# Local attention: order of the value matmuls, of one exponential and of the scaling of probabilities

## The diff under test

Three things change places in the slots of `s2`; no operation is added, removed or resized.

- On PE, `turn_p(o, 2)` comes ahead of `values(o, 1)`, `turn_p(o, 3)` and `values(o, 2)` come behind the projection of q, and `values(o, 3)` behind `scores(2)`. The order of a slot was: values 1, turn 2, scores 0, values 2, turn 3, project q, values 3, scores 2, project k. It is now: turn 2, values 1, scores 0, project q, turn 3, values 2, scores 2, values 3, project k. `values(m, 0)` stays at the end of the slot.
- On ACT, `softmax(1)` comes ahead of the copy of the heads' output to `oT`.
- On DVE and POOL, the reciprocals, the mask and maximum of pair 3, the sum of squares and the scaling of pairs 1 and 3 change places with their neighbours.

```diff
--- before.py
+++ after.py
@@ -557,22 +557,22 @@
                     pe.wait_ge(s2_qT, ordinal(*m, done=1) + L)
                     turn_qk(m, INNER, s2_kps)
                 if valid(*o):
+                    turn_p(o, 2)
                     values(o, 1)
-                    turn_p(o, 2)
                 if valid(*m):
                     scores(0)
-                if valid(*o):
-                    values(o, 2)
-                    turn_p(o, 3)
                 if valid(*n):
                     pe.wait_ge(s2_hT_ok, ordinal(*n, done=1) + L)
                     if not first:
                         pe.wait_ge(s2_rot, ordinal(*n) + L)
                     project(bank[0], 0, s2_q)
                 if valid(*o):
-                    values(o, 3)
+                    turn_p(o, 3)
+                    values(o, 2)
                 if valid(*m):
                     scores(2)
+                if valid(*o):
+                    values(o, 3)
                 if valid(*n):
                     project(bank[1], INNER, s2_k)
                 if valid(*m):
@@ -903,11 +903,11 @@
                     keep_p(3)
                 if valid(*m):
                     softmax(0)
+                    softmax(1)
                 if valid(*o):
                     act.wait_ge(s2_o, ordinal(*o, done=1) + L)
                     act.copy(oT, bank[7].rearrange("p (k n) -> p k n", k=4)).then_inc(s2_oT, 1)
                 if valid(*m):
-                    softmax(1)
                     softmax(2)
                 if valid(*n):
                     act.wait_ge(s2_k, ordinal(*n, done=1) + L)
@@ -1157,10 +1157,10 @@
                     inverse(0)
                     masked(2)
                     maximum(2)
+                    masked(3)
                     inverse(1)
-                    masked(3)
+                    maximum(3)
                     keep_p(0)
-                    maximum(3)
                     inverse(2)
                 if valid(*o):
                     a, b = o
@@ -1168,6 +1168,8 @@
                     dve.tensor_tensor(F1[:, a, b], bank[3][:, 0:D], F0[:, a, b], ALU.add).then_inc(s2_f, 1)
                 if valid(*n):
                     dve.wait_ge(s2_sq, ordinal(t, s, done=1) + L)
+                    dve.tensor_reduce(hss[:, s % 2], sq.rearrange("p (h d) -> p h d", d=DH), AX_X,
+                                      ALU.add).then_inc(s2_ss, 1)
                     if not (isinstance(t, int) and t == 0 and s < 2):
                         dve.wait_ge(s2_kps, ordinal(t, s, 2, done=1) + L)
                     dve.tensor_tensor(qkA[:, s % 2].rearrange("p (j h d) -> p j h d", j=2, d=DH),
@@ -1176,8 +1178,6 @@
                 if valid(*m):
                     inverse(3)
                 if valid(*n):
-                    dve.tensor_reduce(hss[:, s % 2], sq.rearrange("p (h d) -> p h d", d=DH), AX_X,
-                                      ALU.add).then_inc(s2_ss, 1)
                     dve.wait_ge(s2_ss, ordinal(t, s, done=1) + L)
                     src = banks[:, 0:2].rearrange("p j (h two d) -> p j h two d", two=2, d=DH // 2)
                     dst = qkB.rearrange("p (j h two d) -> p j h two d", j=2, two=2, d=DH // 2)
@@ -1582,14 +1582,13 @@
                 L = l * (B * T)
                 n, d, m = (t, s), back(t, s, 1), back(t, s, 2)
 
-                def normalised(p):
-                    pool.wait_ge(s2_rc, ordinal(*m, per=4, done=p + 1) + L * 4)
+                def normalised(u, p):
+                    pool.wait_ge(s2_rc, ordinal(*u, per=4, done=p + 1) + L * 4)
                     pool.tensor_tensor(pr[:, p], pr[:, p], rsm[:, p].unsqueeze(2).broadcast_to([P, 2, 2 * P]),
                                        ALU.mult).then_inc(s2_nm, 1)
 
                 if valid(*m):
-                    normalised(0)
-                    normalised(1)
+                    normalised(m, 0)
                 if valid(*d):
                     a, b = d
                     pool.wait_ge(s2_rn, ordinal(a, b, per=2, done=2) + 2 * L)
@@ -1598,13 +1597,16 @@
                     pool.tensor_tensor(qk, qk, hrn[:, b % 2].unsqueeze(2).broadcast_to([P, 2 * HEADS, DH]),
                                        ALU.mult).then_inc(s2_qk, 1)
                 if valid(*m):
-                    normalised(2)
-                    normalised(3)
+                    normalised(m, 1)
+                    normalised(m, 2)
                 if valid(*n):
                     hold(pool, s2_ss, ordinal(t, s, done=1) + L, held)
                     pool.tensor_scalar(hrn[:, s % 2], hss[:, s % 2], 1e-24, None, ALU.max).then_inc(s2_rn, 1)
                     pool.wait_ge(s2_rn, ordinal(t, s, per=2, done=1) + 2 * L)
                     pool.tensor_tensor(hrn[:, s % 2], hrn[:, s % 2], mhalf[:], ALU.pow).then_inc(s2_rn, 1)
+                if valid(*m):
+                    normalised(m, 3)
+                if valid(*n):
                     pool.wait_ge(s2_rot, ordinal(t, s, done=1) + L)
                     pool.tensor_tensor(qkA[:, s % 2], qkA[:, s % 2], qkB, ALU.add).then_inc(s2_add, 1)
 
```

## The computation

```python
qkv = shift_token(x) @ wqkv
q, k = rotary_xpos(l2norm(q) * qs, l2norm(k) * ksc)
sim = einsum('bhwid,bhwjd->bhwij', bq * 8.0, look_around(bk))     # 128 x 256 a head and window
attn = softmax(where(mask, -max, sim))
out = einsum('bhwij,bhwjd->bhwid', attn, look_around(bv))         # 128 x 64 a head and window
x = x + out @ wo
```

## Where the time went without the edit

| what | value |
|---|---|
| time, median of 3 runs | 2570.97 us (2569.46 to 2570.98) |
| the profiled execution's own time | 2569.45 us |
| its span in the trace | 2567.6 us |
| PE busy | 2380.0 us, 93% |
| DVE busy | 1727.0 us, 67% |
| POOL busy | 1582.3 us, 62% |
| ACT busy | 1023.0 us, 40% |
| granted TensorE clock, mean | 0.969 of full speed |
| within the local attention, 650 to 700 us: PE / DVE / POOL / ACT busy | 50.00 / 36.81 / 39.69 / 28.69 us of 50.00, granted clock 1.00 |
| the chain that ended last, by engine | PE 66%, DVE 11%, POOL 9%, issue 9%, DMA 3% |

### One profiled run, no edit

One profiled execution on the slowest core, in us unless ns is written; L12 is line 12 of the kernel. 1 busy time (PEld: TensorE's weight loads), 2 busy tenths in 40 slices (PEclk: granted clock), 3 DMA queues, 4 the chain that ended last, 5 costly groups with the idle time before them and its releaser, 6 DMA issues.

```text
span 2567.6 us, 36585 instructions
## 1 busy us (share of the span) xinstructions
PE 2380.0 (93%) x10980; PEld 1464.6 (57%) x10980; DVE 1727.0 (67%) x3209; ACT 1023.0 (40%) x2701; POOL 1582.3 (62%) x1351
## 2 busy tenths in 40 slices
PE   7998999999987999999999988998889998669998
PEld 3554566666654555566666654555545554346665
DVE  5887677777733332677777733334488998978886
ACT  4765555655531111555655531112422222122322
POOL 4775777777731111777777731113399989857774
PEclk9999999999988999999999989999999999879999
DMA  4100000000010011000000010010000000000000
GB/s 148 38 0 10 11 9 10 8 8 10 6 59 24 29 32 51 11 9 10 8 8 10 6 34 24 29 32 4 1 1 1 1 1 36 1 1 17 16 16 17
DMA packets 53247, 47.98 MB, mean 19 GB/s; under 512 B 5864, under 2 KB 50608, under 8 KB 52400
## 3 DMA queue, kind: packets, MB, share of 16 engines
q1 hardware_dynamic: 53168, 47.03, 5.8%
HBM read 23.64 MB, written 6.55 MB: 12 GB/s over the span
## 4 chain that ended last, share of the span: by engine, by line
PE 66%; DVE 11%; POOL 9%; issue 9%; DMA 3%; ACT 1%; SPq 0%; POOLq 0%; DVEq 0%; ACTq 0%
PE bank L540 13%; PE bank L613 11%; PE bank L623 6%; PE bank L533 6%; PE bank L513 5%; PE bank L523 5%; PE bank L583 4%; PE bank L685 3%; POOL arena L1693 3%; PE bank L462 3%; DVE arena L1338 2%; PE bank L545 2%; PE bank L494 2%; DVE arena L302 2%; DMA arena<-F 1%
## 5 line engine op out<-in xcount | busy, mean ns | idle before, releaser
L1587 POOL TENSOR_TENSOR arena<-arena 128x512 f32<-128x512 f32 x256 | 266.3, 1041 | 194.6 <-DVE arena L1145 194.6
L540 PE MATMUL bank<-arena 128*128 128x512 f32 x768 | 374.6, 613 | 5.1 <-DVE arena L1186 4.2
L613 PE MATMUL bank<-arena 128*128 128x512 f32 (+1 forms) x704 | 322.6, 603 | 1.0 <-DVE F L1168 1.0
L879 ACT ACTIVATE arena<-arena 128x256 f32<-128x256 f32 x512 | 256.0, 502 | 88.0 <-DVE arena L1140 87.1
L1134 DVE TENSOR_TENSOR arena<-bank,arena 128x512 f32<-128x512 f32 x256 | 175.1, 684 | 129.1 <-PE bank L513 129.1
L1255 DVE SCALAR_TENSOR_TENSOR arena<-bank,arena 128x512 f32<-128x512 f32 x96 | 71.7, 748 | 253.5 <-ACT arena L943 253.5
L943 ACT ACTIVATE arena<-bank,arena 128x512 f32<-128x512 f32 x96 | 65.9, 687 | 430.2 <-PE bank L613 430.2
L314 POOL TENSOR_TENSOR arena<-arena,F 128x2048 f32<-128x2048 f32 x47 | 191.4, 4087 | 51.7 <-ACT F L976 42.9
L613 PEld LDWEIGHTS bank<-arena 128*128 128x128 f32 (+1 forms) x704 | 133.6, 192 | 145.2 <-issue 138.9
L540 PEld LDWEIGHTS bank<-arena 128*128 128x128 f32 x768 | 138.7, 194 | 130.6 <-issue 125.9
L623 PE MATMUL bank<-arena 128*128 128x256 f32 (+1 forms) x768 | 185.3, 386 | 22.7 <-DVE arena L1255 22.7
(11 more groups left out here) (178 smaller groups left out, 4956.7 us busy)
## 6 DMA issues: line engine op xcount, KB each, us to landing
X<-in_x SPq DMA_DIRECT2D x8, 512.0 KB, 3.9
arena<-F SPq DMA_DIRECT2D x64, 64.0 KB
arena<-F SPq DMA_DIRECT2D x16, 256.0 KB
out<-X SPq DMA_DIRECT2D x8, 512.0 KB, 2.9
arena<-F SPq DMA_DIRECT2D x64, 63.5 KB
arena<-F SPq DMA_DIRECT2D x16, 254.0 KB
arena<-in_wqkv SPq DMA_DIRECT2D x2, 1536.0 KB, 6.7
arena<-in_w SPq DMA_DIRECT2D x2, 1386.0 KB, 6.9
```

The lines of the kernel that those rows point to most:

```text
L540: mm = pe.matmul(dst, s2_hT[:, k], wqkv[:, k, lo:lo + 512], start=k == 0, stop=k == KD - 1)
L613: mm = pe.matmul(bank[b + 2 * (j % 2)][0:n, :], w1[:, k, c:c + n], s3_hT[:, k], start=k == 0, stop=k == KD - 1)
L879: i = act.activation(pr[:, p, h], pr[:, p, h], ACT.Exp, bias=nmx[:, p, h:h + 1], accum_out=sm[:, p, h:h + 1])
L1587: pool.tensor_tensor(pr[:, p], pr[:, p], rsm[:, p].unsqueeze(2).broadcast_to([P, 2, 2 * P]), ALU.mult).then_inc(s2_nm, 1)
```

## Forecast, written ahead of the run

TensorE was taken as the bound where the change acts; one fewer return a slot, 0.15 to 0.19 us times 64, saves 10 to 12 us, less a little at fill and drain, giving 2561 us, between 2555 and 2570.

## On the chip

Change in run time: -0.7%.

| | before | after |
|---|---|---|
| time, median of 4 runs each | 2570.81 us (2569.46 to 2570.98) | 2553.37 us (2549.87 to 2553.63) |
| the profiled execution's own time | 2569.45 us | 2553.63 us |
| its span | 2567.6 us | 2551.8 us |
| PE / DVE / POOL / ACT busy | 2380.0 / 1727.0 / 1582.3 / 1023.0 us | 2364.8 / 1723.6 / 1576.0 / 1006.2 us |

The ratio is 0.993, with a 95% interval of 0.9913 to 0.9947: the change makes the kernel 17.4 us faster by the medians. The forecast was 2561 us, and its range ended at 2555.

The account below looks back on a forecast made before the run.

Parts of the forecast that it names:

- Which side: Whole kernel: chances of 0.75 for faster by over 0.2%, 0.14 for within 0.2%, 0.11 for slower.
- What bounds the full slots: Attention, 650 to 700 us: TensorE always busy at full clock, so only shorter own work or a new wait matters.
- The price of a return: Attention slots on TensorE: each return from half-array to whole-array work costs 0.15 to 0.19 us; four become three.
- The delay of the first exponential: Attention slot, pair 0: exponential and scaling about 1.1 us later, leaving some 1.1 us of slack before TensorE needs the result.
- The slower outcome of about 2587 us: Attention: later exponential holds VectorE; a VectorE, ACT, POOL chain stalls TensorE 0.4 us a slot; chance of slower 0.11.
- The ends of the stages: Where a layer fills and drains: only a little taken off the 10 to 12 us saving.

Follow-up runs that it names:

- the first part alone: Kernel before with the new order on TensorE and ScalarE only, the old order on VectorE and GpSimd; 2559.7 us, ratio 0.9961.
- the second alone: Kernel before with the new order on VectorE and GpSimd only, the old order on TensorE and ScalarE; 2565.9 us, ratio 0.999.

## Looking back

### Why the prediction was wrong

**Which side.** Forecast: faster by about 10 us, 2561 us, between 2555 and 2570. Measured: 2553.37 against 2570.81 us, 17.4 us faster, below the range. The direction was right; the sum was too large in one term and lacked another.

**What bounds the full slots.** Forecast: TensorE is busy all the time in the attention's full slots, so a slot shortens only if its own work does. Right for these slots. With the new order on VectorE and GpSimd alone, the 28 full slots of a layer took 415.95 us, as before (415.70); with the new order on TensorE and ScalarE alone they took 412.72, as in the changed kernel. With ScalarE's part of the change undone they still took 412.72.

**The price of a return.** Forecast: each step back from half-array matmuls (scores, values) to whole-array ones costs 0.15 to 0.19 us, and there is one fewer a slot. The mechanism was right: with one return put back, between values 1 and the transposes of pair 2, a slot took 14.89 us in place of 14.74. The Trainium skill ("TensorEngine Tiling (Array Packing)", Tiling Modes, Key Properties) says that a change of the tiling mode, and not of the tile alone, drains the array; the trace agrees on the way back to the whole array, with 0.59 us for four transposes behind values and 0.44 behind whole-array work; on the way in, and between scores and values, it shows no price (scores 1.06 us behind transposes and behind values, values 0.59 behind either), as the forecast assumed. The size was off, and this is one of the two terms that failed: the slot fell by 0.107 us, from 14.847 to 14.740, not by 0.15 to 0.19. The forecast took one return as simply gone. But the returns moved too: two of those before led into transposes and cost 0.15 us each, and the one that took their place leads into a projection and costs 0.19 (1.91 us in place of 1.72). 2 x 0.15 - 0.19 = 0.11. Times 56 full slots that is 6.0 us of gain, where 10 to 12 had been forecast for all 64. The right count was to be had from the rows that the prediction quoted.

**The delay of the first exponential.** Forecast: exponential and scaling of pair 0 come about 1.1 us later and TensorE still doesn't wait. Right: they came 1.04 and 1.03 us later against the top of their slot, and the scaling ended 1.2 us before TensorE wanted it. The slower outcome of about 2587 us, by a chain over VectorE, ACT and POOL, didn't come.

**The ends of the stages: the step that failed.** Forecast: the saving a slot times 64, "less a little where a layer fills and drains", so nothing more could come of the starts and ends. They were the main cause of the measured outcome: of 17.5 us in the two attention stages, 9.9 came from their ends (57.88 and 58.23 us became 53.04 and 53.14) and 1.6 from their starts; only 6.0 came from the full slots. There TensorE is not the bound, it waits for the others, and so the orders on the other engines count. Two terms of the order are read from the traces: 1.0 us a layer up to the transposes of the last q (0.6 of it came with the new order on VectorE and GpSimd alone, 0.4 with that on TensorE and ScalarE alone), and 0.8 us a layer by the earlier copy of the transposes of pair 2 (with values 1 put back ahead of these transposes, it was lost again in both layers). The largest is the clock. TensorE waits 4.2 us and then 2.1 us in the kernel before, 5.0 and 2.2 us in the changed one, and the granted clock falls to about half behind each wait; in the kernel before it stayed at half to the end of the stage, in the changed one it was back at full before the last output projection, which took 2.01 us in place of 3.79. The last two projections of each layer alone give 5.5 us. The proof that the clock is a cause by itself: with nothing changed in the kernel before but 96 transposes in TensorE's idle time at these ends (and a wait ahead of them until their PSUM bank is free), the clock stayed at 1.00 there, the ends took 53.30 and 53.28 us, and the kernel took 2559.14 us, 11.3 less than the 2570.41 beside it.

**The parts and the whole.** The orders on TensorE and ScalarE alone gave 10.0 us, those on VectorE and GpSimd alone 3.8 us; together they gave 17.4. The intervals of these gains (6.7 to 13.4, 0.3 to 5.1 and 13.6 to 22.4 us) leave room for a plain sum, so the times don't prove that more comes of both. The traces, of one execution each, point to it: the whole attention stage fell by 4.1 and 5.3 us, by 0.2 and 1.7 us, and by 8.2 and 9.3 us in the two layers. What appears only with both is mainly the clock at the very end: the last output projection took 3.80 us with the first part alone, 3.40 with the second alone, and 2.01 with both.

**What stays open.** Why the clock came back in time in the changed kernel is not shown, only that it did in both layers. It isn't fixed by the order of the work: with one return put back, both layers ran the same order, and the last projection took 3.79 us in the first and 2.01 in the second. Executions of one kernel differ in the same way: with the new order on TensorE and ScalarE alone they took 2554.34 to 2561.36 us, the two below 2556 us at a mean granted clock of 0.972, the two above 2560.5 us at 0.968. So part of the 17.4 us can be that the clock went the good way in the executions that were timed, and how the clock's share at the ends of the changed kernel would look with its waits filled is open too.

### What to carry to other kernels

Count the steps between matmuls of half the array and of the whole array, and price each by what stands behind it, since a move takes one step away and changes the price of the next (here 0.15 us into transposes, 0.19 into a projection). A change in a software pipeline has two sums: one for the full slots, with the engine that bounds them, and one for fill and drain, where the waits are and other engines bind; here the starts and ends, under a fifth of the stage's time, held two thirds of the gain. Where TensorE waits several microseconds in a drain, look at the granted clock behind the wait: useless transposes in the wait were worth 11.3 us here, about as much as the new order on TensorE and ScalarE (10.0 us).

### What the runs showed of the hardware

- The granted clock fell to 0.50 not only behind the wait of about 4 us, but also behind one of 2.1 us (740.2 to 742.3 us in the kernel before) a few microseconds after it had come back to 1.00; the fall came at about 744 us, after 1.2 us of work and a second wait of 0.8 us.
- Half clock shows in the length of whole-array matmuls directly: eight of 128x256 took 3.79 us at 0.50 and 2.01 at 1.00. The same eight took 2.59 and 1.85 us where the clock came back on the way.
- Entering half-array work cost nothing that the chain shows: scores took 1.06 us behind transposes and behind values, and whether values or a projection came next. The price is in the whole-array instructions behind half-array work.
- Transposes kept the clock up: 32 and 16 transposes of the identity in the two waits held it at 1.00 in both layers, where it fell to 0.50 without them.
- Within one execution, the same order of work ended at full clock in one layer and at half clock in the other, a difference of 1.8 us in one group of eight matmuls.
